# Memory attention: score split without its wait for the ranks, transposes at other steps through one bank, each part written by itself

### What does this kernel compute?

```python
q = (x @ Wq).reshape(b, n, HEADS, DIM) * DIM ** (-0.5)
# per head: similarities to 64 keys on each of two sides
sim = einsum('pbnhd,pkhd->pbnhk', queries, pk_keys)
scores, idx = top_k(sim, 16)                       # on each side
score = scores[0][..., :, None] + scores[1][..., None, :]
final_scores, pk_idx = top_k(score, 16)            # of the 256 sums
kv_scores = softmax(final_scores)
k = einsum('bnhk,bnhkd->bnhd', kv_scores, keys_table[ind])
v = einsum('bnhk,bnhkd->bnhd', kv_scores, values_table[ind])
attn = softmax(where(causal, einsum('bihd,bjhd->bhij', q, k), neg))
out = einsum('bhij,bjhd->bhid', attn, v) @ Wo
```

### What was edited?

GpSimd's split no longer waits for the ranks (`ranked`), only for the normaliser and for the transposes of the item before. The four turns move from steps 16, 18, 20, 22 to 13, 15, 17, 20, and ScalarE's copies to the step after each. The three parts of the scores now all go through bank `m2`, each after the copy of the one before; the ranks go through `m1`. SyncE waits for each part's copy by itself and then issues its two writes, where it waited for the third copy and then issued six.

```diff
--- before.py
+++ after.py
@@ -1432,6 +1432,7 @@
     CAND = 54
     LOW, MARK = -3e38, -2.9e38
     BODY = 81
+    TURNS = (13, 15, 17, 20)
     with Stage(nc, "me") as s:
         wpkT, keysT = s.sb("wpkT", [D // 2, 2 * HEADS, C]), s.sb("keysT", [D // 2, 2 * HEADS, KEYS])
         loads = s.sem("loads")
@@ -1512,14 +1513,13 @@
 
             def spread_scores(m, b):
 
-                sp.wait_ge(block_kept, 4 * m + 3)
-                sp.sem_inc(waited_s, 1)
                 for pair in range(4):
                     reach(sp, spread[pair], 64 * m)
                     sp.sem_inc(waited_s, 1)
                 for part in range(3):
+                    sp.wait_ge(block_kept, 4 * m + part + 1)
+                    sp.sem_inc(waited_s, 1)
                     sp.dma_start(firsts[:, part], staged[0:KEYS, part, :]).then_inc(scattered, 16)
-                for part in range(3):
                     sp.dma_start(seconds[:, part], staged[KEYS:P, part, :]).then_inc(scattered, 16)
                 sp.wait_ge(scattered, 96 * m + 96)
                 for pair in range(4):
@@ -1594,7 +1594,6 @@
                 lo, hi = slice(0, KEYS), slice(KEYS, P)
                 pool.wait_ge(z_ready, m + 1)
                 reach(pool, block_made, 4 * m)
-                pool.wait_ge(ranked, m + 1)
                 st.done(nc.gpsimd.tensor_tensor(shift[:], lowest[:], log_total[:], ALU.subtract))
                 st.then(nc.gpsimd.tensor_copy(part[0][:, :, lo], mine[:, :, 0, :]))
                 st.done(nc.gpsimd.tensor_tensor(rest0[:], mine[:, :, 0, :], part[0][:, :, lo], ALU.subtract))
@@ -1745,24 +1744,23 @@
                     else:
                         pe.wait_ge(block_kept, 4)
                     find_sims(n + 2, (b + 2) % BLOCKS, h if b < BLOCKS - 2 else h + 1, m1)
-                if blocks and 16 <= c < 24 and c % 2 == 0:
-                    part = (c - 16) // 2
+                if blocks and c in TURNS:
+                    part = TURNS.index(c)
                     if part == 0:
                         pe.wait_ge(split_ready, n + 2)
                         if attends:
                             pe.wait_ge(pT_kept, 2 * n)
                         else:
                             pe.wait_ge(block_kept, 3)
-                    elif part == 1:
+                    elif part < 3:
+                        pe.wait_ge(block_kept, 4 * (n + 1) + part)
+                    else:
+                        pe.wait_ge(ranked, n + 2)
                         if attends:
                             pe.wait_ge(added, 2 * n)
                         else:
                             pe.wait_ge(sims_kept, 3)
-                    else:
-                        pe.wait_ge(block_kept, 4 * (n + 1) + part - 1)
-                    if part == 3:
-                        pe.wait_ge(ranked, n + 2)
-                    turn_block(b + 1, part, m1 if part % 2 else m2)
+                    turn_block(b + 1, part, m1 if part == 3 else m2)
 
             def body(n, h, b, blocks=True, more=True, attends=True):
                 for c in range(CHUNKS):
@@ -1872,9 +1870,9 @@
                         attention(c, n - 1, b - 1)
                     if more and c == 6:
                         keep_sims(n + 2, b % 2, m1)
-                    if blocks and 17 <= c < 25 and c % 2:
-                        part = (c - 17) // 2
-                        keep_block(n + 1, b + 1, part, m1 if part % 2 else m2)
+                    if blocks and c - 1 in TURNS:
+                        part = TURNS.index(c - 1)
+                        keep_block(n + 1, b + 1, part, m1 if part == 3 else m2)
                     if more and c == 30:
                         normaliser(n + 2)
                     if more and c == 31:
```

### Where does the old version spend its time?

How to read it: one execution, slowest core, us unless ns; L and a number is a source line. 1 busy time by engine, 2 the same in 40 slices (tenths; PEclk the granted TensorE clock), 3 DMA queues, 4 the chain that set the end, 5 groups by cost and what they waited for, 6 DMA issues and landing times. The chain is left out here.

```text
span 6755.5 us, 109203 instructions
## 1 busy us (share of the span) xinstructions
PE 5340.8 (79%) x32505; PEld 3072.4 (45%) x32505; DVE 4895.5 (72%) x13563; ACT 2428.0 (36%) x5684; POOL 820.2 (12%) x1046
## 2 busy tenths in 40 slices
PE   2565663344659999999999999999999888877868
PEld 1222233222534444444444444444444478866767
DVE  8698998554668888788787787878788554556653
ACT  3323210000224444444444444444444422223333
POOL 2000000676011000001000000100000000002000
PEclk6687875667769999999999999999999955578979
DMA  0000000000011111211112111111121100000000
GB/s 7 2 0 0 0 17 2 4 5 4 2 41 41 44 50 50 57 41 44 50 41 56 52 41 54 41 54 41 47 60 41 34 4 5 5 6 5 0 11 6
DMA packets 202382, 179.08 MB, mean 27 GB/s; under 512 B 45490, under 2 KB 195956, under 8 KB 201460
## 3 DMA queue, kind: packets, MB, share of 16 engines
q1 hardware_dynamic: 192628, 170.53, 9.5%
q0 software_dynamic: 9216, 2.08, 0.5%
HBM read 147.30 MB, written 25.22 MB: 26 GB/s over the span
## 5 line engine op out<-in xcount | busy, mean ns | idle before, releaser
L1644 PE MATMUL me_kv<-me_weight,me_table 128*128 128x484 f32 x4096 | 2104.3, 596 | 0.0
L1916 DVE SCALAR_TENSOR_TENSOR me_weight<-me_d_bank,me_raw 128x484 f32<-128x484 f32 x2048 | 1346.0, 657 | 671.0 <-PE me_d_bank L1635 400.2
L1816 ACT ACTIVATE me_raw<-me_e_bank 128x484 f32<-128x484 f32 x2048 | 1173.1, 573 | 1375.1 <-PE me_e_bank L1627 1352.1
L1627 PE MATMUL me_e_bank<-me_mov_e,me_pick_e 120*128 120x484 bf16 x2048 | 770.1, 376 | 164.7 <-DMA me_mov_e<-me_seconds 158.1
L1644 PEld LDWEIGHTS me_kv<-me_weight,me_table 128*128 128x128 f32 x4096 | 717.2, 193 | 238.0 <-ACT me_kvT L1849 42.1
L1635 PE MATMUL me_d_bank<-me_mov_d,me_pick_d 128*128 128x484 bf16 x2048 | 767.2, 375 | 5.3 <-DVE me_weight L1916 5.1
L1627 PEld LDWEIGHTS me_e_bank<-me_mov_e,me_pick_e 120*128 120x128 bf16 x2048 | 201.1, 98 | 659.1 <-issue 509.9
L1635 PEld LDWEIGHTS me_d_bank<-me_mov_d,me_pick_d 128*128 128x128 bf16 x2048 | 205.1, 100 | 638.4 <-issue 484.8
L1198 PE MATMUL gw_sums<-gw_spread,gw_row_hot 128*121 128x320 f32 x576 | 201.9, 519 | 274.0 <-DVE gw_spread L1247 274.0
L2193 PE MATMUL rc_sum<-rc_a,rc_w 128*128 128x16 bf16 x11568 | 355.8, 174 | 67.6 <-issue 53.0
L2193 PEld LDWEIGHTS rc_sum<-rc_a,rc_w 128*128 128x128 bf16 x11568 | 347.7, 104 | 85.8 <-issue 59.6
(11 more groups left out here) (636 smaller groups left out, 8859.3 us busy)
## 6 DMA issues: line engine op xcount, KB each, us to landing
me_mov_e<-me_firsts SPq DMA_DIRECT2D x512, 181.5 KB
me_mov_e<-me_seconds SPq DMA_DIRECT2D x512, 45.4 KB
me_table<-in_memory SPq DMA_DIRECT2D x32, 512.0 KB, 4.3
me_firsts<-me_staged SPq DMA_DIRECT2D x192, 60.5 KB
me_seconds<-me_staged SPq DMA_DIRECT2D x192, 60.5 KB
gw_src_rows<-src_table,gw_src_at POOLq DMA_INDIRECT x144, 2.4
gw_dst_rows<-dst_table,gw_dst_at POOLq DMA_INDIRECT x144, 2.3
gt_dst_i<-in_L_ffn_edge_index SPq DMA_DIRECT2D x1, 1024.0 KB, 4.9
```

Of the source, the lines that this page charges most:

```text
L1627: nc.tensor.matmul(e_bank[:, c % 2, 0:TK], pick_e[:, c % 2, :], mov_e[b % 2][:, c // 4, c // 2 % 2, :], start=True, stop=True).then_inc(e_ ...
L1644: ins = nc.tensor.matmul(kv[:, b % 2, 0:TK], table[:, c, :], weight[:, c % 4, :], start=(c == 0), stop=(c == CHUNKS - 1))
L1816: nc.scalar.activation(raw[:, c % 4, :], e_bank[:, c % 2, 0:TK], ACT.Exp).then_inc(exped, 1)
L1916: nc.vector.scalar_tensor_tensor(out=weight[:, c % 4, :], in0=d_bank[:, c % 2, 0:TK], scalar=15.5, in1=raw[:, c % 4, :], op0=ALU.is_le, op ...
```

### How long did it take before?

| | |
|---|---|
| time, median of 3 (range) | 6754.19 us (6745.13 to 6754.43) |
| profiled execution: its time; its span | 6757.52 us; 6755.5 us |
| granted TensorE clock, mean over the span | 0.851 of full speed |
| busy over the span: PE, DVE, ACT, POOL | 5340.8, 4895.5, 2428.0, 820.2 us |
| 1960 to 5380 us (memory attention): PE, DVE, ACT, POOL busy | 3258.54, 2719.83, 1662.30, 307.31 us of 3420.00 |
| granted clock there | 0.98 |

### What was predicted before the run?

In memory attention TensorE was taken as nearly full, with its wait for the scores' HBM round trip on the path. 6754 - 150 (wait) + 26 (GpSimd's split against VectorE) = 6630 us, range 6570 to 6700.

### Faster or slower?

Faster: a run takes 2.8% less time than it did.

The kernel after takes 6560.8 us (median of 4 runs, 6549.64 to 6573.15) against 6749.66 us before (4 runs): a ratio of 0.9721, 95% interval 0.9696 to 0.9746, 188.9 us less.

The account below looks back on a forecast made before the run.

Parts of the forecast that it names:

- The wait is path and goes: TensorE's wait for the scores' HBM round trip at each memory attention item's end: 64 x 2.34 = 150 us gained.
- The data would be there about 6 us sooner, against a wait of 2.5: Item's end: third copy some 4 us sooner, four writes (2.4 us) issued before it; TensorE's 2.53 us wait goes.
- The wait costs no more than it lasts: TensorE's wait at each item's end priced at its length, 64 x 2.34 = 150 us, with no further term.
- GpSimd's split beside the exclusive or costs 26 us: Item's start: exclusive ors delayed about 0.9 us an item, half absorbed by VectorE's idle time: 64 x 0.4 = +26 us.
- New places of the four turns cost or bring nothing: Within each memory attention item: the four turns stay four, and their new places were given nothing.
- The slow side, a split that VectorE waits out in full (6918 us): VectorE waits out GpSimd's split at every item: 64 x 4.9 = 314 us against 150 gained; chance 5 in 100.

### Why was the prediction wrong: the wait cost more than its own length?

The change made the kernel 189 us faster, 6560.8 us against 6749.7; the prediction was 6630 us with a range from 6570 to 6700, a gain of 124. The main cause was named: at the end of each of the 64 items TensorE waited some 2.4 us for the scores' round trip through HBM, and the change takes this wait off the path. The forecast gain was too small because the sum priced the wait at its own length alone, where it also brought on half clock worth 53 us, and because it charged 26 us for a collision that cost nothing.

In what follows an ordinary item is one that is not the last of a head and that runs at full clock throughout; 52 items that are not at a head's end were timed.

- **The wait is path and goes: right.** It was taken at 150 us. The step that holds it fell from 3.60 to 1.18 us in ordinary items, and the whole item from 52.04 to 49.78. By the run below that keeps the wait but not the half clock, the wait's own length is worth 6696.8 - 6560.8 = 136 us, by the two intervals give or take some 20.
- **The data would be there about 6 us sooner, against a wait of 2.5: right, with room to spare.** The read back begins 8.0 us sooner in the item. With the separate writes alone, or with the earlier split and turns alone, it begins 4.4 and 3.7 us sooner, and the kernel took 6569.5 and 6557.1 us, within the interval of the whole change; an ordinary item took 49.78 us each time. Each half of the change is enough, and the second to be made gains nothing.
- **The wait costs no more than it lasts: wrong, and the step that failed.** In 28 of the 52 items of the kernel before, TensorE's granted clock stood at half (1.2 GHz) for 3.41 us behind the wait. Such an item took 53.82 us against 52.04: 28 x 1.78 = 50 us. In the kernel after, the clock stays full in all 52. To tell the clock from the rest of the wait, eight products that nobody reads were put into the wait of the kernel before: the wait was still there (its step at 3.54 us), the DMA as busy behind it (0.95 of the time, 0.94 without the products), the half clock was gone from all 52 items, and the kernel took 6696.8 instead of 6749.8 us, ratio 0.9920 (0.9904 to 0.9937): 53 us, for which the prediction had no term. The Trainium skill (TensorE: Matmul & The Clock Gate, Part 1) says that a monitor sets the array's clock by how busy TensorE has lately been, at 1.2 or 2.4 GHz; these traces agree, with 0.50 of full speed behind the wait and 1.00 ahead of it.
- **GpSimd's split beside the exclusive or costs 26 us: wrong in its size, which is nil.** The two do hold each other off: the or takes 1380 ns on average instead of 1215, 0.66 us an item, and the operation of the split that lost most 1487 ns instead of 612. The Trainium skill (SBUF — State Buffer, Who interferes with whom) says that a VectorE instruction with two SBUF inputs contends with a GpSimd one that reads SBUF; the trace agrees. But VectorE had 0.54 us of idle time in the eight steps from the first exclusive or on, and after the change it has 0.00; the first six of them sum to 11.57 us against 11.54. The delay filled the idle time. With GpSimd's wait for the ranks put back the or returned to 1215 ns and the time did not move: 6567.7 us, ratio to before 0.9732 (0.9716 to 0.9748) against 0.9721 (0.9696 to 0.9746). The prediction had seen this idle time and let it take only half of a delay that it put at 0.9 us an item; the delay was 0.66, and nothing of it reached the item's end.
- **New places of the four turns cost or bring nothing: right.** Of the item's 32 steps, numbers 16 and 17 became 0.27 and 0.28 us longer, 18 and 20 0.13 and 0.14 shorter, 24 0.28 shorter: their sum is the same.
- **The slow side, a split that VectorE waits out in full (6918 us): did not come.** GpSimd lost more to VectorE than the reverse: its busy time grew from 4.9 to 8.1 us an item (209.74 us in 43, 374.06 in 46), that of the ors by 0.66.
- **At a head's end little changed.** A wait at the fourth score product of the new head, 6.3 us in five heads before, took 14.3 us in five after, and near the end of each of the five the clock falls to half for 6.8 to 10.2 us; such an item went from 56.99 to 55.14 us only. Its cause stays open.

The sign of it stood in the profile before: the stage that was otherwise all matmul had a mean granted clock of 0.98 and not 1.00 over its 3420 us. With half clock as the only other level, I estimate from 0.98 that some 4% of the stretch, about 140 us, ran at half, which is a place to look at when a wait of TensorE is priced.

### What carries over to other kernels?

A short idle wait on TensorE inside a dense stretch can cost its length and then a stretch at half clock behind it; look at the granted clock and at the durations of the first products behind the wait before summing. When a change moves several things toward the same wait, each may be enough alone: price the margin, and do not add them. A delay on an engine that is not the bound costs only what exceeds its idle time in those very steps; once that idle time is used up (0.54 to 0.00 us here), I expect the next delay to count, which no run shows.

### What did the hardware show that was not expected?

- The length of the wait alone did not decide the clock: one wait of 2.09 us was followed by the half clock (at 3127.20 us), one of 2.53 us was not (at 3720.09). In the 52 items the waits followed by it lasted 2.0 to 2.9 us, the others 1.9 to 3.0. With 1.8 us of products inside the wait, a remaining gap of 0.07 to 1.54 us was followed by the half clock in none of 52 items.
- Each stretch at half clock in these items of the kernel before was 3.41 us long, and it began 0.1 to 1.4 us behind the end of the wait, not in it.
- With VectorE and GpSimd contending, GpSimd paid most: 3.3 us an item against 0.66.
